# Value products by four heads every second step, output products and cross queries spread over a batch

**Trace summary.** How to read it: one execution, slowest core, us unless ns; L and a number is a source line. 1 busy time by engine, 2 the same in 40 slices (tenths; PEclk the granted TensorE clock), 3 DMA queues, 4 the chain that set the end, 5 groups by cost and what they waited for, 6 DMA issues and landing times. The chain is left out here.

```text
span 887.5 us, 15403 instructions; the slowest of 8 cores (876.7 to 887.5 us)
## 1 busy us (share of the span) xinstructions
PE 800.6 (90%) x5794; PEld 460.3 (52%) x5794; DVE 468.0 (53%) x860; ACT 396.2 (45%) x660; POOL 201.5 (23%) x397
## 2 busy tenths in 40 slices
PE   6998999999998998998889997999988999998885
PEld 4554643333353444444545555667575466756663
DVE  5657476888815578878577734214432131134521
ACT  1221246888875657676047784111511211121640
POOL 1003254666314000010097611001010000201000
PEclk9999986999996779999999999999997599979987
DMA  6600000000000000000000070303042040500000
GB/s 181 144 1 1 0 2 2 1 2 2 2 1 1 1 1 1 2 1 1 1 15 19 20 261 1 142 3 107 1 175 85 1 141 1 167 1 1 1 1 15
DMA packets 15366, 33.36 MB, mean 38 GB/s; under 512 B 7744, under 2 KB 11360, under 8 KB 14784
## 3 DMA queue, kind: packets, MB, share of 16 engines
q1 hardware_dynamic: 14720, 30.91, 11.2%
q10 hardware_dynamic: 576, 1.48, 0.6%
HBM read 30.98 MB, written 0.33 MB: 35 GB/s over the span
## 5 line engine op out<-in xcount | busy, mean ns | idle before, releaser
L1769 DVE TENSOR_REDUCE max_all<-units 128x4 f32<-128x1024 f32 (+1 forms) x120 | 144.1, 1202 | 39.5 <-PE units L1591 19.6
L1739 ACT ACTIVATE l0s_statistics_E<-units,scalars 128x512 f32<-128x512 f32 x160 | 105.2, 689 | 27.5 <-PE units L1614 26.4
L2083 ACT ACTIVATE l0s_apply_E<-units,scalars 128x1024 f32<-128x1024 f32 x80 | 87.8, 1114 | 30.2 <-PE units L1973 29.7
L2171 DVE TENSOR_SCALAR l0s_apply_E_int<-l0s_apply_E 128x1024 bf16<-128x1024 f32 x80 | 57.7, 723 | 38.0 <-ACT l0s_apply_E L2083 38.0
L1614 PE MATMUL units<-l0s_statistics_shifted,arena 32*128 32x256 bf16 x320 | 61.5, 284 | 8.4 <-ACT l0s_statistics_E L1739 8.3
L1200 PE MATMUL units<-l0s_wqkv_sb,project_turned 128*128 128x320 f32 x192 | 59.4, 452 | 2.8 <-DMA l0s_wqkv_sb<-in_l0s_wqkv 1.4
L1739 ACT ACTIVATE l0c_statistics_E<-units,scalars 120x512 f32<-120x512 f32 x80 | 51.9, 686 | 15.2 <-PE units L1611 15.0
L1627 PE MATMUL units<-l0s_statistics_E,l0s_statistics_ones 128*32 128x256 f32 x640 | 54.7, 417 | 0.7 <-ACT l0s_statistics_E L1739 0.4
L1200 PEld LDWEIGHTS units<-l0s_wqkv_sb,project_turned 128*128 128x128 f32 x192 | 35.3, 194 | 22.4 <-issue 8.0
L174 PE MATMUL units<-ident_sb 128*128 128x128 f32 x280 | 39.6, 290 | 4.4 <-PEq L727 2.6
L2001 PE MATMUL units<-l0s_apply_E_int,l0s_apply_V 128*32 128x256 bf16 x320 | 35.0, 303 | 7.4 <-DVE l0s_apply_E_int L2171 3.9
(11 more groups left out here) (435 smaller groups left out, 1500.7 us busy)
## 6 DMA issues: line engine op xcount, KB each, us to landing
arena<-in_l0f_w SPq DMA_DIRECT2D x1, 3840.0 KB, 13.7
weights<-in_l1f_w SPq DMA_DIRECT2D x1, 3840.0 KB, 13.9
x_sb<-in_x SPq DMA_DIRECT2D x1, 1600.0 KB, 13.6
arena<-in_l0f_w SPq DMA_DIRECT2D x1, 1600.0 KB, 16.8
weights<-in_l1f_w SPq DMA_DIRECT2D x1, 1600.0 KB, 16.9
l0s_wqkv_sb<-in_l0s_wqkv ACTq DMA_DIRECT2D x3, 480.0 KB, 8.5
ctx_blocks<-l0c_statistics_k_rows SPq DMA_DIRECT2D x28, 37.5 KB, 2.0
x_sb<-in_x SPq DMA_DIRECT2D x3, 320.0 KB, 5.6
```

Source lines behind the costliest of these rows:

```text
L1739: nc.scalar.activation(E[0:key_parts, m % E_UNITS, 0:cols], exp_bank(m)[0:key_parts, 0:cols], ACT.Exp, scale=S[0:key_parts, SCORE:SCORE + ...
L1769: nc.vector.tensor_reduce(G.max_all[:, i * HALVES:(i + 1) * HALVES, AT_ONCE * p:AT_ONCE * (p + 1)] .rearrange("p t h -> p h t"), scores_of ...
L2083: nc.scalar.activation(E[0:kk, n % BUFFERS], unit(n)[0:kk, :, 0:KT * N], ACT.Exp, scale=S[0:kk, SCORE:SCORE + 1]).then_inc(exp_ready.sem, 1)
L2171: nc.vector.tensor_scalar(E_int[0:kk, n % BUFFERS].rearrange("p a n -> p (a n)"), E[0:kk, n % BUFFERS].rearrange("p a n -> p (a n)"), MAGI ...
```

**Old kernel.**

- median of 3 runs: 889.21 us (888.65 to 890.42)
- the profiled execution's own time: 889.28 us
- its span (slowest core, core 6): 887.5 us
- granted TensorE clock, all cores: 0.927 to 0.942 of full speed
- PE busy / DVE busy / ACT busy: 90% / 53% / 45% of the span
- exponentials of the apply (80): first starts at 270.37 us, last at 419.36 us, 1114 ns each
- the 14th, 24th, 34th exponential start: 302.32, 321.78, 339.22 us
- the 44th, 54th, 64th, 74th: 356.57, 373.92, 391.27, 408.62 us

**Task.**

```python
def attention(x, ctx, Wq, Wk, Wv, Wo, bo, heads):      # 20 heads of 16
    q = fq_sym(x @ Wq); k = fq_sym(ctx @ Wk); v = fq_sym(ctx @ Wv)
    scores = jnp.einsum('bhnd,bhmd->bhnm', q, k) * dh ** (-0.5)
    w = jax.nn.softmax(scores, axis=-1)
    w = fq_zero(w)                                     # rounded to 255 levels of the largest weight
    out = jnp.einsum('bhnm,bhmd->bhnd', w, v)
    return out.transpose(0, 2, 1, 3).reshape(b, n, c) @ Wo + bo

h = attention(layer_norm(x), layer_norm(x), Wq1, Wk1, Wv1, Wo1, bo1, heads)
x = x + h
h = attention(layer_norm(x), ctx, Wq2, Wk2, Wv2, Wo2, bo2, heads)   # its queries are the cross queries
```

**Modification.** Value products are made for four heads at a time (one group of 32 PSUM rows each), at every odd step from the third, 8 products in a row; so there are four E_int buffers and five groups a batch. Heads are laid into the output rows accordingly. The first cross query moves from step 5 to step 0 of the following round of ten, the queries of the next batch from step 6 to 5, the second cross query from step 7 to 6. The output tile oT lies in the memory of a weight that is no longer needed. Products with the identity are added ahead of the first scores, ahead of the first transposes, and at steps of the first batch.

```diff
 def head_rows_at(h):
-    return 2 * (h // 4) + h % 2, h // 2 % 2
+    return PER_TILE * (h // (2 * PER_TILE)) + h % PER_TILE, h // PER_TILE % 2
...
-WARM_REDUCED, WARM_MISSING, WARM_LATENT = 7, 3, 2
+WARM_REDUCED, WARM_MISSING, WARM_LATENT = 7, 3, 4
+WARM_SHIFTS, WARM_TURN, WARM_TURNED_NORM, WARM_LIGHT = 8, 3, 5, 3
...
-        BUFFERS = 3
+        BUFFERS, INT_BUFFERS, GROUPS = 3, 4, PAIRS // 2
-        E_int = P.sb("E_int", [128, BUFFERS, 2, KT * N], BF16)
-        oT = P.sb("oT", [128, 3, N])
+        E_int = P.sb("E_int", [128, INT_BUFFERS, 2, KT * N], BF16)
+        oT = G.qw["l0s_wqkv"][:, 0, 0:3 * N].rearrange("p (c n) -> p c n", n=N)
-        USES = {1: [("q", 1)], 2: [("out", 0)], 3: [("q", 2)], 4: [("out", 1)], 5: [("Q", 0)], 6: [("q", 0)],
-                7: [("Q", 1)], 8: [("xT", 0), ("xT", 1)]}
+        USES = {0: [("Q", 0)], 1: [("q", 1)], 2: [("out", 0)], 3: [("q", 2)], 4: [("out", 1)], 5: [("q", 0)],
+                6: [("Q", 1)], 8: [("xT", 0), ("xT", 1)]}
...
+                    if (i, kind, c) == (0, "xT", 0):
+                        for _ in range(WARM_TURNED_NORM):
+                            nc.tensor.matmul(banks[m][:, 0:128], G.ident[:, :], G.ident[:, :], start=True, stop=True)
...
-                def weights_times_v(n):
+                def weights_times_v(m):
+                    i, g = divmod(m, GROUPS)
...
-                    pe.wait_ge(rounded.sem, n + 1)
+                    pe.wait_ge(rounded.sem, 2 * m + 2)
                     for k, kk in enumerate(key_tiles):
-                        for a in range(2):
-                            h = 2 * p + a
+                        for c in range(PER_TILE):
+                            h = g * PER_TILE + c
+                            slot, second = head_rows_at(h)
+                            row = slot % PER_TILE * SLOT
+                            last = nc.tensor.matmul(o_tile(slot // PER_TILE)[row:row + SLOT, :],
                                                     V[0:kk, i % 2, k, h * SLOT:(h + 1) * SLOT],
-                                                    E_int[0:kk, n % BUFFERS, a, k * N:(k + 1) * N],
+                                                    E_int[0:kk, (2 * m + c // 2) % INT_BUFFERS, c % 2,
+                                                          k * N:(k + 1) * N],
...
+                    P.warm_bank(pe, 0, WARM_SHIFTS)
                 pe.wait_ge(*shifts_ready.at(0, 1))
                 bank_use(0, "q", 0)
+                if own_kv:
+                    P.warm_bank(pe, 0, WARM_TURN)
                 for n in range(batches * PAIRS):
                     i, p = divmod(n, PAIRS)
                     scores(i, p)
-                    if n >= 2:
-                        weights_times_v(n - 2)
+                    if n >= 3 and n % 2:
+                        weights_times_v(n // 2 - 1)
...
                     if p not in USES and i == 0:
                         warm(WARM_LATENT)
+                    elif own_kv and i < 1 and (p not in USES or USES[p][0][0] == "q"):
+                        warm(WARM_LIGHT)
...
-                        if n >= BUFFERS:
-                            v.wait_ge(pv_done.sem, n - BUFFERS + 1)
+                        if n >= INT_BUFFERS:
+                            v.wait_ge(pv_done.sem, (n - INT_BUFFERS) // 2 + 1)
```

More of the change, by code:

```diff
@@ L1830, in apply_phase @@
         last_pair_of = [3, 7, 9]
-        o_rows = [128, 128, 64]
         CHUNKS = [(0, 1), (2, 3), (4,)]
-        USES = {1: [("q", 1)], 2: [("out", 0)], 3: [("q", 2)], 4: [("out", 1)], 5: [("Q", 0)], 6: [("q", 0)],
-                7: [("Q", 1)], 8: [("xT", 0), ("xT", 1)]}
+        USES = {0: [("Q", 0)], 1: [("q", 1)], 2: [("out", 0)], 3: [("q", 2)], 4: [("out", 1)], 5: [("q", 0)],
+                6: [("Q", 1)], 8: [("xT", 0), ("xT", 1)]}
         if not own_kv:
@@ L1862, in apply_phase @@
         v_ready = P.event("v_ready", 1)
-        scores_ready, exp_ready, rounded, pv_done = (P.event(n, PAIRS) for n in
-                                                     ("scores_ready", "exp_ready", "rounded", "pv_done"))
+        scores_ready, exp_ready, rounded = (P.event(n, PAIRS) for n in ("scores_ready", "exp_ready", "rounded"))
+        pv_done = P.event("pv_done", GROUPS)
         o_copied = P.event("o_copied", O_TILES)
@@ L1979, in scores @@
                     last.then_inc(scores_ready.sem, 1)
-                def weights_times_v(n):
-                    i, p = divmod(n, PAIRS)
-                    if p == 0:
+                def weights_times_v(m):
+                    i, g = divmod(m, GROUPS)
+                    if g == 0:
                         pe.wait_ge(*v_ready.at(i, 1))
-                    if own_kv and n == 0:
+                    if own_kv and m == 0:
                         pe.wait_ge(context_read, START_LATE)
-                    slots = [head_rows_at(2 * p + a) for a in range(2)]
-                    tile = slots[0][0] // PER_TILE
-                    if i >= 1 and p == 0:
+                    if i >= 1 and g == 0:
@@ L1991, in weights_times_v @@
                         pe.wait_ge(*o_copied.at(i - 1, 3))
-                    if i >= 1 and p == 4:
+                    if i >= 1 and g == 2:
                         pe.wait_ge(*o_copied.at(i - 1, 2))
-                    if p == 8:
+                    if g == 4:
                         pe.wait_ge(*o_copied.at(i, 1))
-                    pe.wait_ge(rounded.sem, n + 1)
+                    pe.wait_ge(rounded.sem, 2 * m + 2)
                     for k, kk in enumerate(key_tiles):
-                        for a in range(2):
-                            row, second = slots[a][0] % PER_TILE * SLOT, slots[a][1]
-                            h = 2 * p + a
-                            last = nc.tensor.matmul(o_tile(tile)[row:row + SLOT, :],
+                        for c in range(PER_TILE):
[3 more added lines that the diff above has]
+                            last = nc.tensor.matmul(o_tile(slot // PER_TILE)[row:row + SLOT, :],
@@ L2002, in weights_times_v @@
                                                     V[0:kk, i % 2, k, h * SLOT:(h + 1) * SLOT],
-                                                    E_int[0:kk, n % BUFFERS, a, k * N:(k + 1) * N],
+                                                    E_int[0:kk, (2 * m + c // 2) % INT_BUFFERS, c % 2,
+                                                          k * N:(k + 1) * N],
                                                     start=k == 0 and not second,
-                                                    stop=k == KT - 1 and bool(second),
+                                                    stop=k == KT - 1 and (second == 1 or g == GROUPS - 1),
@@ L2030, in _ @@
                         warm(WARM_LATENT)
-                for n in (batches * PAIRS - 2, batches * PAIRS - 1):
-                    weights_times_v(n)
+                    elif own_kv and i < 1 and (p not in USES or USES[p][0][0] == "q"):
+                        warm(WARM_LIGHT)
+                weights_times_v(batches * GROUPS - 1)
                 for i in (batches, batches + 1):
@@ L2104, in values @@
                     kp = key_tiles[0]
[L2106 to L2110, removed]
+                    for t in range(KT):
+                        for s in range(2):
+                            out = V[0:kp, i % 2, t, :].rearrange("p (g a r) -> p g a r", a=PER_TILE, r=SLOT)
+                            src = v_scaled[0:kp, t * C:(t + 1) * C].rearrange("p (g a d) -> p g a d", a=PER_TILE, d=DH)
+                            last = nc.vector.tensor_scalar(out[:, s::2, :, s * DH:(s + 1) * DH], src[:, s::2],
+                                                           MAGIC, None, ALU.subtract)
                     last.then_inc(v_ready.sem, 1)
                 def outputs_out(i, c):
-                    v.wait_ge(*pv_done.at(i, last_pair_of[c] + 1))
-                    nc.vector.tensor_copy(oT[0:o_rows[c], c, :], o_tile(c)[0:o_rows[c], :]).then_inc(o_copied.sem, 1)
+                    v.wait_ge(*pv_done.at(i, last_pair_of[c] // 2 + 1))
+                    nc.vector.tensor_copy(oT[:, c, :], o_tile(c)).then_inc(o_copied.sem, 1)
                 def rows_added(i, t):
@@ L2166, in _ @@
                         v.wait_ge(exp_ready.sem, n + 1)
-                        if n >= BUFFERS:
-                            v.wait_ge(pv_done.sem, n - BUFFERS + 1)
+                        if n >= INT_BUFFERS:
+                            v.wait_ge(pv_done.sem, (n - INT_BUFFERS) // 2 + 1)
                         kk = key_tiles[0]
-                        nc.vector.tensor_scalar(E_int[0:kk, n % BUFFERS].rearrange("p a n -> p (a n)"),
+                        nc.vector.tensor_scalar(E_int[0:kk, n % INT_BUFFERS].rearrange("p a n -> p (a n)"),
                                                 E[0:kk, n % BUFFERS].rearrange("p a n -> p (a n)"),
```

**Predicted.** The prediction took the self attention's apply, from its third batch, as bound by TensorE and VectorE in turn. From 889.2 us, 13 us won at the start and 11 us lost gave about 887 us; it predicted 886 us, 868 to 910 us.

**Outcome.** New time over old: 1.0334, so slower.

The changed kernel takes 920.50 us (median of 4 runs) against 889.49 us before (4 runs). The ratio is 1.0334, with a 95% interval of 1.0300 to 1.0369; it leaves one run of the changed kernel out, in which one half of the chip ran at a lower clock. So the kernel became 3.3% slower.

The account below looks back on a forecast made before the run.

Parts of the forecast that it names:

- the price of the waits: TensorE's waits in each apply batch: no overlap with VectorE, 1.65 us more a batch over six batches, at the full clock.
- the other side: Slower outcome, chance 0.42: new idle gaps lower the clock, some 5 us more in half the batches, about 905 us.
- the drain: Work behind the apply's last exponential: 1 us lost at the end, part of the 11 us lost.
- The longer chain: Each apply batch: TensorE's front of about 10.3 us and VectorE's chain no longer overlap, 19.0 us a batch.
- Clock won back at the start: Start of the self attention's apply: warming products fill both idle stretches, 13 us back.
- Value products by four heads: Apply batches: eight value products take about as long as four, 0.40 us, freeing up to 1.6 us of TensorE a batch.

**Why the prediction was wrong.**

**The main cause of the 3.3%.** The new order of steps puts the first cross query right behind the norm's last gain and shift on VectorE, and gathers TensorE's work so that it waits there. On the slowest core TensorE was idle in each batch for 1.85 us ahead of the norm's transposes and for 2.58 us ahead of the cross query, and its granted clock stood at 0.50 (1.2 GHz) for 10 to 14 us of each batch. A batch took 22.6 to 23.6 us instead of 17.35. With both stretches filled by products with the identity, and nothing else changed, a batch took 18.96 us and the kernel 886.42 us instead of 920.50: 34 us were the clock. The new order alone, put into the kernel of before, gave 931.13 us, so the order is enough for the loss. The first of the two stretches is enough for the fall: with only the second filled the clock still fell in each batch, and the kernel took 904.40 us. The Trainium skill, "TensorE: Matmul & The Clock Gate", section "What's actually happening", says that the throttled clock is the default and that activity releases it; the traces agree, with 1.00 throughout a batch once the stretches are filled. Whether it is the idle stretches or how busy TensorE is in all, the runs can't separate, as each filling changes both.

**The step that failed** is the price of the waits. The forecast saw that the new order makes TensorE idle in each batch, but its sum took the full clock for what follows, and kept the fall of the clock for the other side, as "some 5 us more in half of the batches". The mechanism was named and then given the smaller chance. The price of one fall was near, 3.7 to 4.7 us over the 18.96 us at the full clock, but it was paid in every later batch of the slowest core, and once more in the drain, the work behind the last exponential, which took 34.7 us on core 0 against 27.2 to 28.8 us with the stretches filled. The idle stretches were also put at one to nearly two microseconds, and the longer one measured 2.58 us.

The trace of before had evidence for this, though mixed. Of the eight cores four (1, 2, 6 and 7) took 19.5 us for the second batch. On core 6 TensorE was idle for 1.24 us ahead of the first transposes, and the clock was at 0.50 behind it. On cores 0, 3 and 4 the same stretch was as long, the clock stayed at 1.00, and the second batch took 16.9 us; there the clock fell once two batches later. The same product on both cores of that trace:

```profile
311.46 1.38 PE L1025 MATMUL units<-ident_sb,l0s_apply_xn 128*128 128x128 f32 x6 [1.24 <-DVE l0s_apply_xn L283]
```

```profile
302.01 0.92 PE L1025 MATMUL units<-ident_sb,l0s_apply_xn 128*128 128x128 f32 x6 [1.25 <-DVE l0s_apply_xn L283]
```

The first line is core 6, the second core 0. So one such stretch lowered the clock on some cores and not on others. The new order was forecast to make two of them in every batch, some of them longer; that made the lower clock the likelier case in hindsight, not a certain one.

**The longer chain: right.** The forecast was that behind the wait for VectorE, the cross query, two output products and the scores between stand ahead of the fifth step's exponential, and that VectorE's chain to the next gain and shift follows. This was added up to 19.0 us a batch; at the full clock it measured 18.96 us. Some 0.2 us of that belong to the added products, which let the cross query start 0.33 us behind the last gain and shift instead of 0.15 us. The whole sum, 887 us, fits the 886.42 us of the kernel whose clock holds. That agreement is partly luck: the drain was put at 1 us more than before and took 3.7 to 5.3 us more. On core 0 the time from the first exponential to the next phase was 173.7 us with the stretches filled, against 171.7 us before; what this core gained lies in the later phases, which the change leaves alone and which took about 440 to 451 us from core to core.

**Clock won back at the start: the mechanism right, the gain smaller than forecast where it shows.** The added products were to bring 13 us. The first 13 steps of the apply became 10.8 us faster on core 0. With these products alone, in the kernel of before, the kernel took 883.42 us, 0.9898 of before (0.9847 to 0.9949): about 9 us, with 13 us at the edge of the interval. On the slowest core of that run the clock still fell in three later batches.

**Value products by four heads: the duration right, the gain smaller and bound to the clock.** Eight products take 0.40 us, as four did. The Trainium skill, "TensorEngine Tiling (Array Packing)", section "When to Use Tiling", gives four-fold column tiling for a left operand of 32 columns; the trace agrees, with twice the products in the same 0.40 us. But up to 1.6 us a batch was an upper bound. With the old order of steps a batch went from 17.35 to 16.40 us, and only after two idle stretches of 0.65 and 0.71 us, with only 0.39 us of scores between, had been filled: 868.91 us, against 891.45 us unfilled.

**What to carry to other kernels.**

When a change makes an engine with a clock gate wait, price the wait at the lower clock of what follows, not at the wait alone: here some 4 us of idle time in a batch cost another 4 us behind them. Work taken off TensorE can leave its waits closer together and lose more than it saved: value products in half the time, in the old order, gave a batch of 20.5 us instead of 17.35, and 16.40 us once the two waits were filled. So look at what stands between two waits, and fill them with products whose results nobody reads before judging the change. Such products are not free: where the clock was already down, seven of them took 3.36 us and held the real work back by about 1.5 us. And a product that depends on another engine's long chain belongs some steps behind the end of that chain, where it has slack, rather than where the table of TensorE alone looks even: with the cross queries put back to their later steps the changed kernel took 891.45 us instead of 920.50.

**What the runs showed of the hardware.**

- Short waits were enough. Two idle stretches of 0.65 and 0.71 us with 0.39 us of scores between were followed by the clock at 0.50 in each batch. In the kernel of before, stretches of 0.33, 0.30 and 0.71 us, as much in all, with more work between left it at 1.00 over 90 us of the profiled core. On core 0 of the same run the same three stretches were once followed by a fall: the output product behind them took 3.31 us instead of 1.88, and the batch 18.99 us instead of 17.35. In the kernel with both stretches filled one of 1.13 us left the clock at 1.00, and one of 1.25 us did so on some cores of the kernel of before and not on others. The length of one stretch alone doesn't decide; the runs don't give the rule.
- The same product's duration in the timeline tells where the clock fell: four products of scores take 0.39 us at the full clock and 0.61 at half, a cross query's six 2.08 and 3.84 us. The busy share of TensorE hardly moved (90% to 89%) while the kernel became 31 us slower.
